# The order of TensorE's products, state sums and expert matmuls in a scan step, and the place of softplus's Ln on ScalarE

## The diff under test

On TensorE a step k's order was: sum of step k-2; first product of step k+1; transposes; expert's first matmul; second product of step k+1; expert's second matmul. It becomes: first product of step k+1; transposes; sum of step k-2; second product; the two expert matmuls. On ScalarE the Ln of softplus moves from the head of step k+1 to step k, behind the decays and ahead of the diagonals. VectorE, GpSimd, the buffers and the waits stay as they are.

```diff
             def scan(img, k):
-                if k >= SUM_LAG:
-                    sum_states(img, k - SUM_LAG)
-                if k == STEPS:
-                    for at in range(STEPS - SUM_LAG + 1, STEPS):
-                        sum_states(img, at)
                 if k + 1 < STEPS:
                     product(img, k + 1, 0)
                 if k in TURN_AT:
                     turn_u(img, *TURN_AT[k])
+                for at in range(k - SUM_LAG, STEPS if k == STEPS else k - SUM_LAG + 1):
+                    if at >= 0:
+                        sum_states(img, at)
+                if k + 1 < STEPS:
+                    product(img, k + 1, 1)
                 for i in e_steps(img, k):
                     hidden(0, i)
-                if k + 1 < STEPS:
-                    product(img, k + 1, 1)
                 for at in range(k - E_SLAG, k if k == STEPS else k - E_SLAG + 1):
                     for i in e_steps(img, at):
                         summed(0, i)
@@
                 if k in SOFT_AT:
                     softplus(img, SOFT_AT[k], 0)
                     softplus(img, SOFT_AT[k], 1)
-                if k - 1 in SOFT_AT:
-                    softplus(img, SOFT_AT[k - 1], 2)
                 if k + 1 < STEPS:
                     decays(img, k + 1)
+                if k in SOFT_AT:
+                    softplus(img, SOFT_AT[k], 2)
                 if k + ND < STEPS and act_builds(img, k + ND):
                     build(img, k + ND)
```

## What the kernel has to compute

```python
def _mamba(x, in_proj_w, conv_w, conv_b, x_proj_w, dt_proj_w, dt_proj_b, A_log, Dvec, out_proj_w):
    ...
    dt = jax.nn.softplus(dbc[..., :DT_RANK] @ dt_proj_w.T + dt_proj_b)
    Bm = dbc[..., DT_RANK:DT_RANK + D_STATE]
    Cm = dbc[..., DT_RANK + D_STATE:]
    A = -jnp.exp(A_log)
    dA = jnp.exp(dt[..., None] * A)
    dBu = dt[..., None] * Bm[:, :, None, :] * xs[..., None]
    ...
    _, hs = jax.lax.associative_scan(combine, (dA, dBu), axis=1)   # h = dA * h + dBu
    y = jnp.einsum('blds,bls->bld', hs, Cm) + xs * Dvec
    y = y * jax.nn.silu(z)
    return y @ out_proj_w.T
```

## Baseline

| what | value |
| --- | --- |
| time, median of 3 runs | 765.57 us (762.08 to 769.48) |
| the profiled execution: its own time / its span | 763.57 us / 761.8 us |
| PE, DVE, ACT, POOL busy | 85%, 72%, 63%, 54% |
| scans on VectorE (L1474) | 128 of 2276 ns |
| diagonals on VectorE, both halves (L1423, 128x1024) | 12 of 2227 ns |
| product (L844), sum of states (L870), opening a sum (L857) in the chain that ended last | 11%, 10%, 3% |
| VectorE idle just ahead of the scan that follows an opened sum, image 0, steps 11, 19, 27 | 1.79, 0.23, 2.38 us |
| scan of image 0 / of image 1 in the span | about 180 to 363 us / about 440 to 645 us |

### One profiled run, no edit

One profiled execution on the slowest core, in us unless ns is written; L12 is line 12 of the kernel. 1 busy time (PEld: TensorE's weight loads), 2 busy tenths in 40 slices (PEclk: granted clock), 3 DMA queues, 4 the chain that ended last, 5 costly groups with the idle time before them and its releaser, 6 DMA issues.

```text
span 761.8 us, 22494 instructions; the slowest of 8 cores (754.8 to 761.8 us)
## 1 busy us (share of the span) xinstructions
PE 650.8 (85%) x9976; PEld 347.4 (46%) x9976; DVE 548.8 (72%) x492; ACT 483.0 (63%) x867; POOL 409.6 (54%) x208
## 2 busy tenths in 40 slices
PE   6857799897878789888977868787899999989998
PEld 2733444346454455545323445444545444444443
DVE  1488613878888899989466799898999997141343
ACT  3424475787696879865484486968687877343332
POOL 1495101005878688979200078777899999235000
PEclk9889899985888979999996689898999999999999
DMA  8000000021444434343000233333443342013321
GB/s 248 22 0 2 1 1 0 0 58 36 106 106 106 106 106 122 100 112 86 0 0 1 85 78 106 107 108 91 109 119 93 91 112 71 30 41 93 88 69 55
DMA packets 21235, 54.61 MB, mean 72 GB/s; under 512 B 3474, under 2 KB 4770, under 8 KB 21138
## 3 DMA queue, kind: packets, MB, share of 16 engines
q1 hardware_dynamic: 21138, 53.17, 26.3%
HBM read 47.07 MB, written 1.38 MB: 64 GB/s over the span
## 4 chain that ended last, share of the span: by engine, by line
PE 59%; DVE 19%; ACT 10%; issue 5%; DMA 3%; POOL 3%; SPq 1%; DVEq 0%; ACTq 0%; POOLq 0%
PE ps L844 11%; PE ps L870 10%; DVE arena L1474 10%; PE ps L965 7%; PE ps L949 6%; PE ps L857 3%; ACT arena L1195 2%; POOL arena L1654 2%; ACT arena L1178 2%; PE ps L707 2%; PE ps L589 2%; PE ps L760 2%; PE ps L716 2%; PE ps L901 2%; PE ps L799 2%
## 5 line engine op out<-in xcount | busy, mean ns | idle before, releaser
L1654 POOL TENSOR_TENSOR arena<-arena 128x1024 f32<-128x1024 f32 x126 | 298.3, 2380 | 160.5 <-DVE arena L1474 154.6
L1474 DVE TENSOR_TENSOR_SCAN arena<-arena,ps 128x1024 f32<-128x1024 f32 x128 | 289.2, 2276 | 18.0 <-PE ps L844 9.0
L844 PE MATMUL ps<-arena 64*64 64x64 f32 x8192 | 162.2, 232 | 57.2 <-DVE arena L1474 40.5
L844 PEld LDWEIGHTS ps<-arena 64*64 64x64 f32 x8192 | 144.2, 144 | 126.7 <-issue 58.5
L1195 ACT ACTIVATE arena<-arena,a_neg 128x1024 f32<-128x1024 f32 x128 | 141.4, 1139 | 18.6 <-DVE arena L1474 17.7
L870 PE MATMUL ps<-arena,sum_w 128*64 128x512 f32 x512 | 133.9, 644 | 1.7 <-DVE arena L1500 1.5
L1178 ACT ACTIVATE arena<-sum_w,b_t 128x64 f32<-128x64 f32 x376 | 94.6, 335 | 11.7 <-PE ps L844 11.6
L1243 ACT ACTIVATE arena<-ps,vec 128x512 f32<-128x512 f32 x64 | 43.9, 687 | 81.2 <-PE ps L949 81.2
L1667 POOL TENSOR_TENSOR arena<-arena,w_head 128x512 f32<-128x512 f32 x32 | 51.7, 1615 | 28.8 <-ACT arena L1243 28.3
L949 PE MATMUL ps<-x_in,w 128*128 128x512 f32 x128 | 67.1, 612 | 0.0
L965 PE MATMUL ps<-arena,w 128*128 128x512 f32 x128 | 66.7, 612 | 0.0
(11 more groups left out here) (160 smaller groups left out, 743.6 us busy)
## 6 DMA issues: line engine op xcount, KB each, us to landing
arena<-bc_dram SPq DMA_DIRECT2D x128, 256.0 KB, 4.1
w_head<-cw_dram SPq DMA_DIRECT2D x32, 256.0 KB, 3.3
arena<-arena SPq DMA_DIRECT2D x36, 128.0 KB, 3.7
x_in<-in_x SPq DMA_DIRECT2D x2, 512.0 KB, 6.5
w<-in_W SPq DMA_DIRECT2D x1, 1024.0 KB
out<-y SPq DMA_DIRECT2D x4, 256.0 KB, 2.8
w_mamba<-in_mamba SPq DMA_DIRECT2D x1, 768.0 KB
w_head<-in_head SPq DMA_DIRECT2D x1, 576.0 KB, 7.1
```

The costliest lines, as they stand in the source:

```text
L844: mm = pe.matmul(to[CG * j:CG * j + CG, q, :], u_t[d][rows, b, q, CG * i:CG * i + CG], diag[rows, k % ND, j, q, :], start=True, stop=True)
L1474: dve.tensor_tensor_scan(hb[:, n % NHB, :], da[:, n % NDA, :], u_banks(i), 0.0, ALU.mult, ALU.add).then_inc(h_scanned, 1)
L1654: pool.tensor_tensor(hb[:, n % NHB, :], hb[:, n % NHB, :], cb[:, k % NC, :], ALU.mult).then_inc(hc_ready, 1)
```

## A guess before measuring

VectorE was taken as the bound in the scan. The loop's plain steps, transposes and openings came to +19 us, the earlier Ln to -7.5, net about +11: 776 us, 8 times in 10 between 765 and 786.

## On the chip

Slower: a run takes 3.1% more time than it did.

The change makes the kernel slower: 1.031 of the time before, with a 95% interval of 1.025 to 1.037. Its median is 791.86 us, that of the kernel before 767.53 us with the runs beside it; the profiled execution spans 784.3 us, against 761.8 us before. In kernel.py after the change the lines behind the edit stand two higher: the scan is L1472 (L1474 before), VectorE's wait for Ln L1443 (L1445), its diagonals L1421 (L1423). L844, L857, L870 and L818 keep their numbers.

A forecast was written before the change was run, and what follows sets the result against it.

The forecast's parts named there:

- a loop in the state buffers: First scan of step k+1 waits for step k-2's sum, now behind the first product: together +19 us over both images.
- the earlier Ln: Ln ahead of ScalarE's diagonals comes in time for VectorE; wait counted twice per image, about 1.9 us each, -7.5 us.
- Plain steps: Image 0's late steps: 3.2 us of path against 2.7 of other VectorE work, about 0.4 us each; 12 steps, +5.
- Steps with transposes: Transposes add 0.64 us to the path: image 0, five steps at 1.0 us each, +5; image 1, four steps, +4.
- the opened sums: Opening a sum adds 1.91 us to the path: three in image 0, less idle time already there, +3; image 1 +2.
- the openings in step 2 of each image: Not counted: in the softplus steps VectorE's extra work was to cover the loop.
- the openings of image 1: Opened sums in image 1, where VectorE's diagonals otherwise hide the loop from step 17: +2 us.
- The expert matmuls last: Expert matmuls on TensorE are beside VectorE's bound and give nothing.

## Afterwards

### Why the prediction missed

The prediction was that the change costs time through a loop in the state buffers and gives less back by the earlier Ln: slower, 776 us, with a range of 765 to 786. The direction and the loop were right. The size was not: the kernel took 791.86 us, 1.031 (1.025 to 1.037) of the time before, +24 us where +11 were forecast.

- **Main cause.** The state buffers are three steps deep, so the first scan of step k+1 needs the sum of step k-2. The change puts this sum behind the first product of step k+1, and that product waits for the first scan of step k. Scan, product and sum then follow each other in a ring. The scans waited 50.1 us for the sums; all their idle time was 18.0 us before and 54.5 after. With the sum alone put back ahead of the product the kernel took 0.990 of the time before (0.984 to 0.996), and its scans 36.4 us less than with the whole change. With the changed order kept, but the sum of a step earlier in that place, the wait was gone too and the kernel took 1.004 (1.001 to 1.008); 10 us of the loss in the scans stayed, behind a second product and a gating that came late.
- **The sum, term by term.** In the scans of both images, Ln's move and the expert matmuls' place gave -11.1 us with the sum left ahead; the sum behind the product cost +17.8 us in plain steps and those with transposes, and +18.6 us more with the openings, +25.3 together. Forecast were -7.5, +14 and +5.
- **Plain steps: right.** Forecast was +0.4 us for a step (3.2 us of path against 2.7 of other work, which is rather 0.5); measured 5.51 us against 4.95, +0.56 (0.45 us of idle time, and scans that no longer overlap at their ends). Twelve such steps were counted in image 0, and ten took 5.51 us. Steps with transposes were forecast at +1.0 us; the scans behind transposes alone waited 1.09 us seven times, 1.39 once and twice not at all. The Trainium skill's "Perfetto Trace Analysis", under "Optimization Strategy", reads one gap repeated through a stretch, on the engine that should be saturated, as a possible sign of too few buffers. The 0.45 us ahead of the first scan of image 0's plain steps are such a gap, but the buffers were as many before: their release came later.
- **The step that failed: the opened sums.** The prediction had +5 us for them. In the trace the scans behind the eight openings waited 31.7 us on the slowest core, against 9.7 us before: +22 us. Putting only the openings back ahead of the product took 18.6 us off the scans. Three things were missing in the term. First, the openings in step 2 of each image were not counted, as VectorE's softplus work was to cover the steps with softplus, and their scans lie in step 3, which is one; there the wait grew from 2.00 to 4.09 us and from 1.31 to 3.31. Second, the openings of image 1 were put at +2 us; even at the full clock their waits (1.59 to 2.81 us behind steps 10, 18 and 26) come to about +4. Third, the largest: the price, 1.91 us from a row at the full clock, does not hold at the lower one. At the full clock the scans behind the openings of image 0's steps 18 and 26 waited 2.36 and 2.58 us, which is about 0.4 + 1.91; that of step 10 waited 2.81 in the kernel with only Ln put back. On the slowest core of the changed kernel they waited 4.0 to 5.5, as seven of its eight openings and the products ahead of them ran at least in part at the lower clock (an opening 2.2 to 3.8 us, a product 1.4 to 2.0 instead of 1.16). That is about 10 of the 22 us. The profile before had such rows: four of its eight openings took 3.54 to 3.68 us at a granted clock of 0.53 to 0.55.
- **What goes with the lower clock.** In the changed order nothing runs on TensorE while VectorE gates the finished block and makes its first scan. In image 0's steps 18 and 26 TensorE idled 2.5 to 2.7 us ahead of the product, on every core; of these 16 openings nine ran at least in part at the lower clock. With at most 0.83 us of idle time ahead of the opening in these steps, before the change and with the openings put back, none of 32 did. The Trainium skill's "TensorE: Matmul & The Clock Gate", under "HAM oscillation — how this bites in real kernels", says that waits between bursts of matmuls throttle the engine again, so that the next burst starts slow; the nine openings agree, and the seven behind the same idle time at the full clock do not.
- **Ln: the mechanism was right, the adding was wrong.** Forecast was -7.5 us, from two waits in each image. Alone, in the old order, the move took 12.4 us off the scans. VectorE had waited for Ln ten times, four times 2.3 to 2.5 us and six times 0.34; of these 11.3 us all went but for 1.4. On top of the new TensorE order the move was worth 415.9 - 414.1 = 1.8 us, no more than the spread of the cores. Where the ring holds VectorE back, the waits for Ln are only 2.0 us in all even in its old place, so the gain and the loss do not add: with the old Ln the order costs 27 us, with the new one 36. About 4 us of this difference lie behind the openings, which ran at the lower clock more often with Ln moved; why is not shown.
- **The expert matmuls last: right.** No effect was forecast. The kernels that differ in their place, the sum being ahead in both, are 1.3 us apart in the scans. In image 1's late steps both the old and the new order show most steps of VectorE at about 6.85 us (two scans of together 4.45 and diagonals of 2.55, overlapping), which hides most of the ring.

What makes the clock fall on one core and not on another behind the same idle time stays open.

### What to carry to other kernels

Before a consumer that frees a buffer is moved behind a producer, write down who waits for that buffer and walk the ring once: here first scan, first product, sum, next first scan, with the durations of each, against the bound engine's own work between the same two scans. Price each term in the step where the ring is longest, and at both levels of the clock where the profile before shows both. Where two parts of a change touch the same steps, don't add their gains: a wait that one part creates can swallow what the other saves.

### What the runs showed of the hardware

The same four matmuls of an opening took 1.98 us at a granted clock of 1.00 and 3.78 us at 0.50. Behind the same 2.74 us of idle time, in step 26 of image 0, four cores of the changed kernel ran them at 1.00, three at 0.50 and one at 0.78. In a ring through TensorE this made a wait of 2.58 us into one of 5.50. A price that is read from the trace of one core can be either of the two.
